# A transformer layer on eight cores: where the second half block's two layer norms stand in the order, and which buffer the second half of the input uses

**Profiler page.** How to read it: one execution, slowest core, us unless ns; L and a number is a source line. 1 busy time by engine, 2 the same in 40 slices (tenths; PEclk the granted TensorE clock), 3 DMA queues, 4 the chain that set the end, 5 groups by cost and what they waited for, 6 DMA issues and landing times.

```text
span 6498.4 us, 70660 instructions; the slowest of 8 cores (6452.4 to 6498.4 us)
## 1 busy us (share of the span) xinstructions
PE 5542.0 (85%) x25312; PEld 2633.0 (41%) x25792; DVE 2041.6 (31%) x3693; ACT 1630.0 (25%) x2176; POOL 13.1 (0%) x28
## 2 busy tenths in 40 slices
PE   0769898898988988899887998879988898988988
PEld 0334444444434444344443444434443344444444
DVE  2241332413333134322334223351232513324132
ACT  1222123311233113222132211422114321233111
POOL 0000000000000000000000000000000000000000
PEclk9889999999988999899998999989999999998999
DMA  9992351123512245122441234311442113511234
GB/s 146 126 154 73 120 170 67 78 85 114 176 50 87 81 125 180 65 72 78 128 164 57 73 96 128 140 78 52 126 149 88 78 65 114 175 62 78 89 114 148
DMA packets 162374, 690.50 MB, mean 106 GB/s; under 512 B 19122, under 2 KB 19251, under 8 KB 133940
## 3 DMA queue, kind: packets, MB, share of 16 engines
q1 hardware_dynamic: 158260, 608.37, 29.0%
q0 software_dynamic: 3776, 77.60, 6.9%
HBM read 696.38 MB, written 77.59 MB: 119 GB/s over the span
## 4 chain that ended last, share of the span: by engine, by line
PE 77%; DVE 7%; issue 5%; ACT 5%; DMA 4%; another core or an unknown queue 1%; DVEq 0%; SPq 0%; ACTq 0%; POOL 0%; POOLq 0%
PE pb L352 30%; PE pb L963 14%; PE pb L1151 10%; PE pb L1139 10%; PE pb L1234 8%; PE pb L405 3%; DMA REG<-s_fd 2%; PE pb L432 2%; DVE REG L774 1%; PE pb L707 1%; DVE X L826 1%; ACT TTR L526 1%; DMA REG<-x_in 1%; ACT REG L537 1%; DMA CB_G<-c_gate_b 1%
## 5 line engine op out<-in xcount | busy, mean ns | idle before, releaser
L352 PE MATMUL pb<-FMB,REG 128*128 128x512 bf16 x4000 | 886.6, 381 | 26.2 <-DMA REG<-s_mlp 18.0
L963 PE MATMUL pb<-M1R,TTR 128*128 128x512 bf16 x4016 | 882.4, 379 | 12.8 <-ACT M1R L369 8.6
L352 PE MATMUL pb<-REG,M1R 128*128 128x512 bf16 x3008 | 706.2, 396 | 162.0 <-DVE REG L780 122.7
L1234 PE MATMUL pb<-M1R,REG 128*128 128x512 bf16 x3008 | 681.0, 385 | 63.0 <-DMA REG<-s_fd 39.5
L1139 PE MATMUL pb<-FMB,REG 128*128 128x512 bf16 x3008 | 721.2, 380 | 12.7 <-DVE FMB L1087 9.7
L1151 PE MATMUL pb<-FMB,REG 128*128 128x512 bf16 x3008 | 719.8, 379 | 3.6 <-DVE M1R L1188 0.2
L1183 DVE TENSOR_SCALAR REG<-pb 128x512 f32<-128x512 f32 x384 | 265.6, 692 | 1094.8 <-PE pb L1151 1094.8
L352 PEld LDWEIGHTS pb<-FMB,REG 128*128 128x128 bf16 x4096 | 402.2, 98 | 506.9 <-issue 32.2
L963 PEld LDWEIGHTS pb<-M1R,TTR 128*128 128x128 bf16 x4096 | 400.2, 98 | 492.0 <-issue 12.6
L979 DVE TENSOR_SCALAR TTR<-pb,CB_M 128x512 f32<-128x512 f32 x128 | 96.1, 751 | 1591.9 <-PE pb L963 1591.9
L352 PEld LDWEIGHTS pb<-REG,M1R 128*128 128x128 bf16 x3072 | 311.2, 102 | 564.6 <-issue 233.3
(11 more groups left out here) (108 smaller groups left out, 3169.4 us busy)
## 6 DMA issues: line engine op xcount, KB each, us to landing
TTR<-s_mlp SPq DMA_DIRECT2D x128, 1024.0 KB, 4.9
REG<-s_fg SPq DMA_DIRECT2D x384, 256.0 KB, 2.8
REG<-s_fu SPq DMA_DIRECT2D x384, 256.0 KB, 2.8
REG<-s_fd SPq DMA_DIRECT2D x128, 768.0 KB, 4.7
M1R<-s_gate SPq DMA_DIRECT2D x8, 4096.0 KB, 13.6
REG<-s_mlp SPq DMA_DIRECT2D x16, 2048.0 KB, 12.4
REG<-s_mlp SPq DMA_DIRECT2D x8, 4096.0 KB
y_out<-X POOLq DMA_DIRECT2D x16, 2048.0 KB, 7.4
```

Of the source, the lines that this page charges most:

```text
L352: ins = t.matmul(psum[bank][:, 0:512], wsb[:, w_tile(m, k) * P:(w_tile(m, k) + 1) * P], rhs_fn(s, k), start=(k == 0), stop=(k == n_k - 1))
L963: ins = t.matmul(psum[bank][:, 0:512], A_RING[:, slot + k * P:slot + (k + 1) * P], M1[:, k * 512:(k + 1) * 512], start=(k == 0), stop=(k = ...
L1234: ins = t.matmul(psum[bank][:, 0:512], W_BIG[:, slot + k * P:slot + (k + 1) * P], M1[:, k * 512:(k + 1) * 512], start=(k == 0), stop=(k == ...
```

**Old kernel.**

| what | value |
|---|---|
| time, median of 2 runs | 6484.15 us (6475.74 to 6492.56) |
| the profiled execution's own time | 6500.44 us |
| its span (slowest of 8 cores; all 6452.4 to 6498.4) | 6498.4 us |
| TensorE (PE) busy | 5542.0 us, 85% of the span |
| VectorE (DVE) busy | 2041.6 us, 31% |
| ScalarE (ACT) busy | 1630.0 us, 25% |
| mean granted TensorE clock | 0.938 to 0.943 of full speed |
| the chain that ended last, by engine | PE 77%, DVE 7%, issue 5%, ACT 5%, DMA 4% |

**Task.**

```python
def _forward(x, ...):                         # x: already normalized once
    xn = _layernorm(x, norm1_w, norm1_b)
    gate, gate_gate = jnp.split(xn @ gate_w + gate_b, 2, axis=-1)
    gate, gate_gate = silu(gate), silu(gate_gate)
    u  = xn * gate @ state_w + state_b
    Bm = gate_gate @ state_w + state_b
    delta = softplus(mean(xn @ state_w + state_b, axis=-1, keepdims=True))
    y = _selective_scan(exp(-delta), delta * Bm * u)      # h = dA*h + dBu
    x = x + (y @ out_w + out_b)
    x2 = _layernorm(x, norm2_w, norm2_b)
    return x + gelu(x2 @ mlp_w1 + mlp_b1) @ mlp_w2 + mlp_b2

def _ffn(x, w_gate, w_up, w_down):            # w_*: integers / 127
    return (silu(x @ w_gate.T) * (x @ w_up.T)) @ w_down.T

x = x + _forward(_layernorm(x), ...)
x = x + _ffn(_layernorm(x), ...)
```

**Modification.** The change is of order and of place. The layer norm before the FFN for half 1 (`emit_ln3(1)`) is emitted ahead of the first gate and up stage instead of behind it. XS1 is gone: half 1 of the next block's input is loaded into T1 as half 0 is, once half 0 has been read there, and its statistics, T2, Z and X1 are emitted behind the second FFN tail; before, its statistics were emitted ahead of the down stage of half 1 and its T2 and Z ahead of the second FFN tail. The functions `emit_A_stats` and `emit_A_zt` are one function again, `emit_A_chain`.

```diff
@@ -172,7 +172,6 @@
         R1 = small("R1", [1, 1024], F32)
         R2 = small("R2", [1, 1024], F32)
 
-        XS1 = SCBC
         A_BC = SCBC[:, 0:1024]
         D_BC = SCBC[:, 2048:3072]
         BCH = [SCBC[:, 1024:2048], SCBC[:, 3072:4096]]
...
@@ -448,19 +447,17 @@
                 CM[name] = pr.dma(sy, "sync", "ql", dst2, src2)
             sync_sec(f)
 
-        def emit_A_stats(b, s, x1_gate=()):
-            XB = T1 if s == 0 else XS1
-
+        def emit_A_chain(b, s, defer_x1gen):
             def fx(sy):
                 if s == 0:
                     for mk in reg_free["T1"]:
                         pr.wait(sy, "sync", mk)
                 else:
-                    for mk in x1_gate:
-                        pr.wait(sy, "sync", mk)
+                    pr.wait(sy, "sync", CM[f"x1g{b}_0"])
+                    pr.wait(sy, "sync", CM[f"zx{b}_0"])
                 CM[f"x{b}_{s}"] = pr.dma(
                     sy, "sync", "ql",
-                    XB[:, :], x_in[b, s].rearrange("p tt d -> p (tt d)"))
+                    T1[:, :], x_in[b, s].rearrange("p tt d -> p (tt d)"))
             sync_sec(fx)
 
             def fv(dv):
...
@@ -514,9 +511,6 @@
                 pr.wait(dv, "dve", CM[f"ln1f{b}_{s}"])
             dve_sec(fv)
 
-        def emit_A_zt(b, s):
-            XB = T1 if s == 0 else XS1
-
             def fzt(ac):
                 pr.wait(ac, "act", CM[f"ln1f{b}_{s}"])
                 for mk in reg_free["T2"]:
...
@@ -536,22 +530,16 @@
                     g = s * NTT + tau
                     ins = ac.activation(
                         Z[:, g * 1024:(g + 1) * 1024],
-                        XB[:, tau * 1024:(tau + 1) * 1024], AF.Identity,
+                        T1[:, tau * 1024:(tau + 1) * 1024], AF.Identity,
                         scale=MVA[:, s * 4 + tau:s * 4 + tau + 1],
                         bias=MVA[:, 8 + s * 4 + tau:8 + s * 4 + tau + 1])
                 CM[f"zx{b}_{s}"] = pr.inc(ins, "act", 1)
             act_sec(fzt)
             reg_free["T2"] = [CM[f"t1{b}_{s}"]]
-
-        def emit_A_chain(b, s, defer_x1gen, x1_gate=()):
-            emit_A_stats(b, s, x1_gate)
-            emit_A_zt(b, s)
             if not defer_x1gen:
                 emit_X1gen(b, s)
 
         def emit_X1gen(b, s):
-            XB = T1 if s == 0 else XS1
-
             def fg(dv):
                 if x1_store_marks[s] is not None:
                     pr.wait(dv, "dve", x1_store_marks[s])
...
@@ -562,10 +550,12 @@
                     nb = MVA[:, 8 + s * 4 + tau:8 + s * 4 + tau + 1]
                     rp1 = MVA[:, 16 + s * 4 + tau:16 + s * 4 + tau + 1]
                     ins = dv.tensor_scalar(X1[:, g * 1024:(g + 1) * 1024],
-                                           XB[:, tau * 1024:(tau + 1) * 1024],
+                                           T1[:, tau * 1024:(tau + 1) * 1024],
                                            rp1, nb, ALU.mult, ALU.add)
                 CM[f"x1g{b}_{s}"] = pr.inc(ins, "dve", 1)
             dve_sec(fg)
+            if s == 1:
+                reg_free["T1"] = [CM[f"x1g{b}_{s}"], CM[f"zx{b}_{s}"]]
 
         def emit_A_tail_sub(b, s, xn_marks):
             fills = tm_to_fm_pe(T2, [CM[f"t1{b}_{s}"]], "act")
...
@@ -1284,8 +1273,8 @@
                 gp_sec(fst)
 
             zn0, zn0_pe = emit_zn(0)
+            emit_ln3(1, [zn0_pe])
             h0 = emit_gu(0, zn0, reg_free["M1"])
-            emit_ln3(1, [zn0_pe])
             zn1, _ = emit_zn(1)
             d0base = emit_down(0, h0)
             ffno0 = emit_fev4(0, d0base)
...
@@ -1293,9 +1282,7 @@
             ffn_gu_done = pr.mark("pe")
             emit_ffn_tail(0, ffno0)
             if b + 1 < n_blocks:
-                emit_A_stats(b + 1, 0)
-                emit_A_zt(b + 1, 0)
-                emit_A_stats(b + 1, 1, x1_gate=[m11_pe])
+                emit_A_chain(b + 1, 0, defer_x1gen=True)
                 emit_X1gen(b + 1, 0)
             d1base = emit_down(1, h1)
             ffno1 = emit_fev4(1, d1base)
...
@@ -1303,10 +1290,10 @@
                 wmix_free_next = pr.mark("pe")
                 reg_free["FMB"] = [ffn_gu_done]
                 emit_A_tail_sub(b + 1, 0, pending_xn[0])
-                emit_A_zt(b + 1, 1)
             emit_ffn_tail(1, ffno1)
             reg_free["M1"] = [pr.mark("pe")]
             if b + 1 < n_blocks:
+                emit_A_chain(b + 1, 1, defer_x1gen=True)
                 emit_X1gen(b + 1, 1)
                 emit_A_tail_sub(b + 1, 1, pending_xn[1])
 
...
@@ -1316,8 +1303,6 @@
             reg_free["B2"] = [endpe, enddve]
             reg_free["B3"] = [endpe, enddve]
             reg_free["SCBC"] = [endpe, enddve]
-            if b + 1 < n_blocks:
-                reg_free["SCBC"].append(CM[f"zx{b + 1}_1"])
             if b + 1 < n_blocks:
                 wmix_free = wmix_free_next
             else:
```

More of the change, by code:

```diff
@@ L471, in fv @@
                     dv.bn_stats(BN6A[:, g * 12:g * 12 + 6],
-                                XB[:, tau * 1024:tau * 1024 + 512])
+                                T1[:, tau * 1024:tau * 1024 + 512])
                     ins = dv.bn_stats(BN6A[:, g * 12 + 6:g * 12 + 12],
-                                      XB[:, tau * 1024 + 512:(tau + 1) * 1024])
+                                      T1[:, tau * 1024 + 512:(tau + 1) * 1024])
                 m0 = pr.inc(ins, "dve", 1)
@@ L592, in emit_A_full @@
             emit_A_tail_sub(b, 0, xn_bysub[0])
-            emit_A_chain(b, 1, defer_x1gen=False,
-                         x1_gate=[CM["wms"], CM["wsum"]])
+            emit_A_chain(b, 1, defer_x1gen=False)
             emit_A_tail_sub(b, 1, xn_bysub[1])
```

**After the run.** The kernel now needs 2.3% more time.

The kernel after takes 6631.66 to 6638.83 us, against about 6484 us before: 1.0227 times the time, with a 95% interval of 1.0212 to 1.0243. That is about 147 us more (0.0227 x 6484). In some executions the cores of one die ran at a lower granted clock; the times and comparisons here leave those out, and where few runs remain, an experiment has no interval and its stages are read on the undisturbed die (cores 4 to 7).

The account below looks back on a forecast made before the run. No engine is saturated where the change touches; the VectorE and ScalarE chain ahead of TensorE's next group counts. 6484 + 147 (boundaries) - 48 (early layer norm) = 6583 us, 1.5% slower, range 6525 to 6635 us.

Parts of the forecast that it names:

- main term: At 7 block boundaries, half 1's statistics wait for the second FFN tail's adds: 21 us more each on TensorE, 147 us.
- The step that failed most: Half 1's input load through the shared buffer should land before its statistics can start; no cost counted outside the boundaries.
- the gain of the early layer norm: Around the first gate/up stage, half 1's layer norm going first gains 6 us per block, 8 x 6 = 48 us.
- the second down stage was put at nothing: The forecast sum has no term for the second down stage; it holds only 147 us lost and 48 us gained.
- The wait of 17.55 us: TensorE's wait after the first gate/up stage, 8 times, is replaced by a stall of about 10.5 us.
- some low clock: Slower clock behind the new gate/up stall, allowed for in counting 6 us gained per block.
- the input load would land in time: At block boundaries, the input load should land before half 1's statistics can start at 3363.70, and the gate weights too.
- The rival in the forecast: Early layer norm costs the gate/up stage nothing: 140 us back against 147, time near 6490 us; no separate chance given.

**Why the prediction was right about the boundary, and some 50 us too low in the sum.**

The forecast was 6583 us with a range up to 6635 us, 1.5% slower; measured were 6631.66 to 6638.83 us, 2.27% slower: the right direction and the right main term, with times on both sides of the upper edge of the range. The step that failed most is the one that let the shared input buffer cost nothing outside the block boundaries: it delayed the start of the kernel by about 25 us, a term that the sum did not have. Two more terms were off by about 12 us each: the gain of the early layer norm was too large, and the second down stage was put at nothing.

**The main cause of the loss is the place of the next block's half 1 statistics in VectorE's order, and it was foreseen.** They stand behind the adds of the second FFN tail, and the normalized input T2 and TensorE's transposes hang on them: 21.25 us more at each of 7 block boundaries, 149 us. The forecast said 21 us and 147. On ScalarE and TensorE the order at this place is the same before and after; only VectorE's differs. With the buffer of half 1 given back and its load issued as early as before, but the statistics left behind the tail, the boundary still took 48.6 us (27.6 before, 48.8 after), and the kernel took 1.0192 times the time of before. With the layer norm moved alone, so with the statistics in their old place and the buffer too, it took 27.4 us.

**The early layer norm of half 1 gains, but less than forecast: 36 us and not 48.** The wait of 17.55 us was to become one of about 10.5 us; it became 10.5 us. The 7 us saved were to leave 6 after some low clock. That allowance was too small: the first eight matmuls behind the wait took 3.29 us where 1.73 us is usual, 1.6 us more. The granted clock was 0.51 of full speed in the last 7 us of the wait (the level of 1.2 GHz), still 0.50 while most of these eight matmuls ran, and 1.00 (2.4 GHz) behind them. The transposes and the down stage that follow became 0.8 us longer, for a reason that no run shows. The gain in these stages was 4.7 us per middle block where the forecast had 6. The Trainium skill says on the page "TensorE: Matmul & The Clock Gate", in Part 1 under "What's actually happening", that "the default state is throttled, and activity releases the throttle"; this stretch of the trace agrees, with 0.51 in the last 7 us of the wait and 1.00 in the flow of matmuls behind it. With the layer norm moved alone, these stages gained 4.9 us per block, and a whole middle block 3.8 us, since the second down stage gives a part back (below); with everything changed but this, the kernel took 1.0279 times the time of before and not 1.0227.

**What the sum left out is the start of the kernel: about 25 us.** The forecast counted 7 boundaries, and said that the input load would land in time. At the boundaries that held. But the first block's half 1 also goes through the one buffer, with nothing to hide behind: on one core its load was issued only when half 0 had been read, at 132.78 us and not at 97.26, and its statistics began 53 us after that and not 35. The first gate matmul came at 222.3 us and not at 195.2 (means over the cores). Some of the delay was hidden, since before the gate matmuls had waited for their weights anyway (22.57 us on that core). With only this first half put into its own buffer again, the kernel took 6609.5 to 6610.5 us, 21 to 29 us less.

**The second down stage with the tail ahead of it was taken as unchanged, and cost 1.7 us per block, about 13 us in all.** The timeline of the kernel after shows the place (L1223 is the matmul of the down stage, L531 writes Z, L1240 empties the down banks):

```profile
3383.33 10.52 PE L1223 MATMUL pb<-M1R,REG 128*128 128x512 bf16 x48 [0.53 <-DMA REG<-s_fd]
...
3393.69 4.62 ACT L531 ACTIVATE REG<-TTR,MVA 128x1024 bf16<-128x1024 f32 x4
...
3399.62 2.06 ACT L1240 ACTIVATE REG<-pb 128x512 f32<-128x512 f32 x4
...
3400.36 11.87 PE L1223 MATMUL pb<-M1R,REG 128*128 128x512 bf16 x48 [6.51 <-ACT REG L1240]
```

TensorE waits less for the down weights (13.2 us in the whole kernel, 39.5 before) and starts the stage earlier; but ScalarE empties the banks no earlier, because it normalizes half 0 first, so the saved wait comes back there (45.5 us, 19.8 before), and the 48 matmuls behind this longer wait take 11.87 us where 10.52 is usual. Two runs split the 1.7 us. With the layer norm moved alone, the input as before, the tail and this stage took 58.29 us, 0.85 us more than before; with the layer norm and the statistics as after, but half 1's input in its own buffer and loaded early, they took 58.20 us, and 59.12 as after. So about half comes with the early layer norm, and about half with the missing input load ahead of the down weights. Why the layer norm lengthens this stage is not shown.

27 at the start, 149 at the boundaries, -36 for the layer norm, 13 in the second down stages, and some -9 us ahead of the FFN, between the first gate matmul of a block and its first gate/up stage, make the 144 us of the stages. The forecast had 0, 147, -48, 0 and 0, in all 99.

The rival in the forecast, that the early layer norm would cost the gate/up stage nothing and so nearly make up for the rest, did not come about: TensorE ran out of free banks after four groups of eight matmuls and waited 84.5 us in 8 stages.

**What to carry to other kernels.**

Where engines run in program order, ask of each chain behind which instructions of its own engine it is emitted: a load that is issued 78 us before its use does not help when the chain behind it stands behind a tail that ends late. A chain moved to the end of a block, where TensorE has nothing else in its order, is paid on TensorE in full: 21 us of VectorE and ScalarE work here. And count the fill of the pipeline with the boundaries: a buffer shared by two halves also delays the first load, when no earlier block covers it.

**What was not expected of the hardware.**

A load of 2 MB of the input took 53 us from its issue to its first use at the start of the kernel after, and 35 us in the kernel before, while the median of all 16 such loads of the kernel after was 9.4 us from issue to landing. At that time the weights of 8 MB were being cast from memory to memory (issued at 103.80 us, done 88 us later). From 130 to 186 us the 16 DMA engines of this core were busy all the time (a share of 1.00 to 1.01) and moved 133 to 141 GB/s. That these casts slow the load is likely from the times, but it was not isolated: a load of 4 MB of gate weights was issued half a microsecond behind it.
